# Spreading the second gate over the partitions: a DRAM round trip in place of a diagonal matrix and two fp32 products

### What does this kernel compute?

```python
mod = (_silu(L0_c) @ L0_wmod).reshape(L0_c.shape[0], 6, 1, -1)
sa, ca, ga, sb, cb, gb = (mod[:, 0], mod[:, 1], mod[:, 2], mod[:, 3], mod[:, 4], mod[:, 5])
ga = (2 * (ga >= 0) - 1) * jnp.maximum(jnp.abs(ga), 0.25)
gb = (2 * (gb >= 0) - 1) * jnp.maximum(jnp.abs(gb), 0.25)
h = _layernorm(x, axis=-1) * (1 + ca) + sa
x = x + ga * _L0_attn_ref(h, Wq, Wk, Wv, W_G, W_O)      # retention, 8 heads of 128
h = _layernorm(x, axis=-1) * (1 + cb) + sb
x = x + gb * _L0_ffn_ref(h, W1, b1, phases, w_real, w_imag, W2, b2)
# _L0_ffn_ref: hidden = x @ W1 + b1; act = relu(hidden + amplitude * sin(theta + 0.1 * hidden)); act @ W2 + b2
# a core holds one sequence: S = 2048 rows, D = 1024, feed-forward width 4096
```

### What was edited?

Only the second gate is touched. The column is clamped on VectorE as before, but no diagonal blocks are built, the two fp32 products and the two copies of ScalarE are gone, and so is the place `row` in the rotation of the PSUM banks. Instead SyncE writes the column to 1024 numbers in DRAM behind the first store of the last retention tile, and before its fifth store it waits for that write and loads the row back, broadcast to the 128 partitions. VectorE waits for this load where it waited for the copies, at fk = 27 of the first tile. The first gate keeps its diagonal matrix and its products.

```diff
@@ bank_table
     for fk in range(32):
-        if fk == 9:
-            order += [("row", 0), ("row", 1)]
         order.append(("w1", 0, fk))
@@ build_program
+    gb_h = nc.dram_tensor("gb_scratch", [1, D], F32).ap()
-    diag = [at("diag0", 77824, [128, 8, 128]), at("diag1", 194560, [128, 8, 128])]
+    diag = at("diag0", 77824, [128, 8, 128])
@@ SyncE
                 for g in range(8):
+                    if g == 1:
+                        sync.wait_ge(s_gbc, 1)
+                        sync.dma_start(gb_h.rearrange("o (k p) -> p (o k)", p=128), gb_c[:, :],
+                                       allow_slow_non_contiguous=True
+                                       ).then_inc(s_gbw, 16)
+                    if g == 4:
+                        sync.wait_ge(s_gbw, 16)
+                        sync.dma_start(gb[:, :], gb_h.to_broadcast([128, D])).then_inc(s_gbl, 16)
                     res_store(24 + g)
@@ TensorE
-                def gate_rows(i):
-
-                    tensor.wait_ge(s_diag, i + 1)
-                    if i == 0:
-                        tensor.wait_ge(s_mask, 8)
-                        tensor.wait_ge(s_ktm, 8)
-                        p = [psum[3], psum[4]]
-                    else:
-                        p = [take(("row", half)) for half in range(2)]
+                def gate_rows():
+
+                    tensor.wait_ge(s_diag, 1)
+                    tensor.wait_ge(s_mask, 8)
+                    tensor.wait_ge(s_ktm, 8)
                     for half in range(2):
-                        tensor.matmul(p[half][:, :], ones[:, :], diag[i][:, 4 * half:4 * half + 4, :],
-                                      start=True, stop=True
-                                      ).then_inc(s_rowf if i == 0 else sem_full(("row", half)), 1)
+                        tensor.matmul(psum[3 + half][:, :], ones[:, :], diag[:, 4 * half:4 * half + 4, :],
+                                      start=True, stop=True).then_inc(s_rowf, 1)
...
                             if fk % 8 == 0:
                                 tensor.wait_ge(s_w1[fk // 8], 128)
-                            if fk == 9:
-                                gate_rows(1)
                         p = take(("w1", t, fk))
@@ ScalarE
                         if t == 0:
                             last_tail(fk)
-                        if t == 0 and fk == 9:
-                            gate_copy(1, gb)
                         wait_full(scalar, key)
@@ VectorE
-                def clamp_column(nm, col, dg):
+                def clamp_column(nm, col):
...
-                    after(vector.tensor_mul(col[:, :], sgn_c[:, :], col[:, :]))
-                    vector.tensor_mul(dg[:, :, :], id_bf[:, :].unsqueeze(1).to_broadcast([128, 8, 128]),
-                                      col[:, :].unsqueeze(2).to_broadcast([128, 8, 128])).then_inc(s_diag, 1)
+                    return vector.tensor_mul(col[:, :], sgn_c[:, :], col[:, :])
...
                         if t == 0 and fk == 4:
-                            clamp_column("gb", gb_c, diag[1])
+                            clamp_column("gb", gb_c).then_inc(s_gbc, 1)
...
                         if t == 0 and fk == 27:
                             vector.wait_ge(s_b2, 16)
-                            wait_copied(vector, ("row", 1))
-                            wait_copied(vector, ("row", 0))
+                            vector.wait_ge(s_gbl, 16)
                             vector.tensor_mul(gbb2[:, :], gbb2[:, :], gb[:, :]).then_inc(s_gbb2, 1)
```

More of the change, by code:

```diff
@@ L308, in build_program @@
         s_rowc = sem("s_gate_rows_copied")
+        s_gbc = sem("s_second_gate_clamped")
+        s_gbw = sem("s_second_gate_written")
+        s_gbl = sem("s_second_gate_rows_loaded")
         s_gbb2 = sem("s_gated_b2_ready")
@@ L898, in _ @@
                         if t == 1 and j == 11:
-                            gate_rows(0)
+                            gate_rows()
                         vg(t, j)
@@ L1013, in centre_left, with gate_copy @@
                     op.then_inc(s_wva, 1)
-                def gate_copy(i, dst):
+                def gate_copy():
                     for half in range(2):
[L1017 to L1024, removed]
+                        scalar.wait_ge(s_rowf, half + 1)
+                        scalar.activation(ga[:, half * 512:(half + 1) * 512], psum[3 + half][:, :], AF.Copy
+                                          ).then_inc(s_rowc, 1)
                 def vg_copy(t, j):
@@ L1158, in _ @@
                         if t == 1 and j == 11:
-                            gate_copy(0, ga)
+                            gate_copy()
                         vg_copy(t, j)
@@ L1507, in _ @@
                                     mod_column("ga", k, ga_c)
-                                clamp_column("ga", ga_c, diag[0])
+                                after(clamp_column("ga", ga_c))
+                                vector.tensor_mul(diag[:, :, :],
+                                                  id_bf[:, :].unsqueeze(1).to_broadcast([128, 8, 128]),
+                                                  ga_c[:, :].unsqueeze(2).to_broadcast([128, 8, 128])
+                                                  ).then_inc(s_diag, 1)
                                 ln_stats(from_stream(2), [2, 3])
```

### What did one profiled run look like?

The page is one execution under the profiler, slowest core; times in us unless marked ns, Lnnn a source line. Parts: engine busy times, 40 slices in busy tenths (PEclk is TensorE's granted clock), DMA queues, the critical chain, the costliest instruction groups (busy, mean ns, idle before and its releaser), DMA issues.

```text
span 832.7 us, 13608 instructions; the slowest of 8 cores (825.9 to 832.7 us)
## 1 busy us (share of the span) xinstructions
PE 795.0 (95%) x4156; PEld 379.7 (46%) x4156; DVE 507.7 (61%) x1022; ACT 329.1 (40%) x766; POOL 92.8 (11%) x158
## 2 busy tenths in 40 slices
PE   3889799999999999989999999999999999999998
PEld 2334354455455545543444444444444444444443
DVE  6685559888848776868873157762257822477422
ACT  3465696466637644664231204322023320134000
POOL 5157011010000033112133000000000000000000
PEclk9999899999999999999999999999999999999999
DMA  8999976699477889999999642042220242100121
GB/s 250 238 322 214 242 223 177 124 236 193 111 173 172 177 190 218 214 212 176 226 163 183 111 152 76 30 76 78 78 94 1 69 97 77 63 1 0 45 79 54
DMA packets 79768, 116.94 MB, mean 140 GB/s; under 512 B 39377, under 2 KB 39633, under 8 KB 79698
## 3 DMA queue, kind: packets, MB, share of 16 engines
q1 hardware_dynamic: 60544, 71.32, 32.5%
q0 software_dynamic: 18576, 44.57, 27.5%
q10 hardware_dynamic: 578, 0.18, 0.1%
HBM read 113.95 MB, written 16.78 MB: 157 GB/s over the span
## 4 chain that ended last, share of the span: by engine, by line
PE 80%; DMA 9%; DVE 4%; ACT 2%; issue 2%; SPq 1%; POOL 1%; DVEq 0%; ACTq 0%; POOLq 0%
PE pb L880 27%; PE pb L937 25%; PE pb L757 10%; PE pb L746 8%; PE pb L851 5%; DMA wg<-L_attn_W_G 3%; DMA xres<-L_attn_X 2%; DMA x_scratch<-xres 2%; PE pb L716 1%; DMA wvf<-L_attn_Wv 1%; DMA x<-L_attn_X 1%; DVE wo L1355 1%; ACT junk L1061 1%; PE pb L831 1%; PE pb L815 1%
## 5 line engine op out<-in xcount | busy, mean ns | idle before, releaser
L937 PE MATMUL pb<-hT,w1q 128*128 128x512 bf16 x1024 | 225.5, 381 | 0.1
L880 PE MATMUL pb<-w2q,act 128*128 128x512 bf16 x1024 | 221.7, 379 | 0.0
L1210 ACT ACTIVATE u<-pb,be_c 128x512 bf16<-128x512 f32 x128 | 87.7, 687 | 224.9 <-PE pb L937 219.2
L937 PEld LDWEIGHTS pb<-hT,w1q 128*128 128x128 bf16 x1024 | 100.2, 98 | 121.3 <-issue 3.0
L880 PEld LDWEIGHTS pb<-w2q,act 128*128 128x128 bf16 x1024 | 100.2, 98 | 120.8
L1571 DVE SCALAR_TENSOR_TENSOR t<-u,ap_c,pb 128x512 f32<-128x512 bf16 x128 | 95.5, 746 | 44.5 <-ACT u L1210 43.0
L1599 DVE TENSOR_TENSOR t<-pb,gb 128x512 f32<-128x512 f32 x32 | 22.1, 691 | 149.5 <-PE pb L880 149.5
L1575 DVE TENSOR_SCALAR act<-t,vecs_sb 128x512 bf16<-128x512 f32 x128 | 62.3, 487 | 13.7
L757 PE MATMUL pb<-hT,wq 128*128 128x512 bf16 x256 | 63.2, 392 | 0.2 <-DVE qring L1382 0.2
L757 PE MATMUL pb<-hT,wk 128*128 128x512 bf16 x256 | 60.5, 379 | 0.3
L851 PE MATMUL pb<-wo,gT 128*128 128x512 bf16 x256 | 60.5, 379 | 0.2 <-DVE t L1571 0.2
(11 more groups left out here) (146 smaller groups left out, 816.3 us busy)
## 6 DMA issues: line engine op xcount, KB each, us to landing
row<-wmod_T POOLq DMA_DIRECT2D x32, 512.0 KB, 7.1
slot<-wmod_T SPq DMA_DIRECT2D x16, 512.0 KB, 10.6
xres<-L_attn_X SPq DMA_DIRECT2D x32, 256.0 KB, 6.5
x_scratch<-xres SPq DMA_DIRECT2D x32, 256.0 KB, 5.0
slot<-x_scratch SPq DMA_DIRECT2D x16, 512.0 KB, 5.8
w1q<-L_ffn_W POOLq DMA_DIRECT2D x32, 256.0 KB, 22.3
w2q<-L_ffn_W POOLq DMA_DIRECT2D x32, 256.0 KB, 11.0
xres<-x_scratch SPq DMA_DIRECT2D x32, 256.0 KB, 3.0
```

Source lines behind the costliest of these rows:

```text
L880: mm = tensor.matmul(p[:, :], act[:, fk, c * 128:(c + 1) * 128], w2[fk // 8][:, fk % 8, half * 512:(half + 1) * 512], start=(first and fk ...
L937: mm = tensor.matmul(p[:, :], w1[q][:, dk, f * 128:(f + 1) * 128], hT0[:, dk, :], start=(dk == 0), stop=(dk == 7))
L1210: scalar.activation(u_b[n % 2][:, :], bank(key)[:, :], AF.Sin, bias=be_c[:, fk:fk + 1], scale=0.1).then_inc(s_sin, 1)
```

### How fast was the old version?

| what | before |
|---|---|
| time, median of 3 runs | 838.3 us (832.53 to 840.81) |
| the profiled execution: its time / span of its slowest core | 834.29 us / 832.7 us |
| spans of the 8 cores | 825.9 to 832.7 us |
| granted TensorE clock of the cores, share of full | 0.994 to 0.998 |
| busy: TensorE / VectorE / ScalarE / GpSimd | 795.0 / 507.7 / 329.1 / 92.8 us |
| chain of work that ended last: TensorE / DMA / VectorE / ScalarE | 80% / 9% / 4% / 2% |
| moved by DMA | 116.94 MB, mean 140 GB/s |
| DMA packets under 512 B | 39377 of 79768 |

### What was predicted before the run?

TensorE was taken to bound the kernel around the change, with VectorE behind after the attention tail. A gross gain of 3.3 to 4 us less perhaps 1 us gave 3 us net: 835.3 us, range 829.5 to 841.0.

### Did it help?

New time over old: 1.0222, so slower.

The kernel became slower: 856.08 us, median of 4 runs (854.64 to 856.26), 1.0222 times the time of before, with an interval of 1.019 to 1.0254. The kernel before had a median of 838.3 us over 3 runs here, and of 834.8 and 834.0 us over 12 and 19 runs beside the experiments, so the 3 us that were forecast lie within its own spread.

A forecast was written before the change was run, and what follows sets the result against it.

The forecast's parts named there:

- the price of a small packet: Scattered write of 1,024 four-byte elements on SyncE's queue: some 41 ns a packet, about 2.6 us of the DMA engines.
- The way to the slower side: Write lands late, SyncE waits with last stores behind, second weights come 9 us later: 843 us; over 1% slower 0.07.
- What the removal frees: First feed-forward tile: tenth product starts near 384.3 us instead of 387.65, shorter bank waits follow; gross gain 3.3 to 4 us.
- the gain would stay: Whole kernel: of the gross 3.3 to 4 us perhaps 1 us comes back, leaving a net gain of 3 us.
- the loss at the W2 loads: Delayed stores hold up GpSimd's second-weight loads, whose last quarter has only 2.5 us of slack; perhaps 1 us lost.

### Why was the prediction wrong?

The forecast was 835.3 us, 3 us faster; it came out at 856.1 us, 2.2% slower.

**The main cause is the write of the gate column to DRAM as 1,024 packets of four bytes.** Added alone to the old kernel, with nobody waiting for it before the end and nothing loaded back, it cost 2.5% (1.0254 times the time, 1.0189 to 1.0319). The same 4 KB as 128 packets of 32 bytes (the row then comes back in another order), all else as in the changed kernel, left no difference to the old kernel that the runs resolve (1.0017, 0.9995 to 1.004). While the small write is on its way (31.3 us on the slowest core), the residual loads land after 21 us instead of 7.5, VectorE waits 23.2 us for them, and TensorE 18.1 us for VectorE; some 3.2 us more go to a lowered clock behind the stalls. With the 4.1 us that were saved this is 17.2 of the 17.5 us by which the stage grew.

**The step that failed is the price of a small packet.** The forecast took 41 ns each from the recorded time of 5,034 packets of SyncE's queue, which it read as the transposes' small ones, and came to 2.6 us of the DMA engines for the write. Those packets were not of four bytes: 2.51 MB in 5,034 packets are some 500 bytes each. Run in a stretch where no weights were loading, the write took 10.0 to 19.1 us on the eight cores, 0.16 to 0.30 us per packet on an engine; among the weight loads of the changed kernel it took 29.2 to 35.7 us. Nor is a packet's record in the profile its price: with the write on ScalarE's queue, the small packets' own records filled 2.1% of the engines in 12 us in which the weight queue moved 545 packets, where the old kernel's moved 1,034.

**The way to the slower side was named, but with the wrong link and about a quarter of the size.** It was to be SyncE standing at its wait for the write, with the last stores behind it, and 843 us, 4.7 us over before in place of 17.8. The write was late as described, but SyncE never stood at that wait: on all eight cores the write had landed 0.4 to 2.5 us before SyncE issued the residual load ahead of it. Nor was the wait needed for the loss: without it the old kernel with the write alone lost as much. Nor is it the order within SyncE's queue: with the write moved to ScalarE's queue the kernel was just as slow (1.0247), and on the slowest core SyncE's transfers issued behind it did not start for over 6 us. From then on the three queues moved 148, 124 and 147 packets in 4 us. The Trainium skill, "DMA: Bandwidth & Descriptors", section "Queues, rings and completion order", says that an engine goes round the queues that have work, packet by packet; the nearly equal counts agree.

**What the removal frees was sized rightly.** 3.3 to 4 us was the forecast, for the two products, their bank wait and the diagonal; from the clamp of the gate column to the first output projection the stretch went from 9.15 to 5.04 us, 4.1 us.

**That the gain would stay was wrong as well.** Without the write, with the broadcast load alone, the kernel was as fast as before (1.0013, 0.9993 to 1.0034) and not 3 us faster. One core had the whole gain, a stage from the clamp to the first product with W2 of 55.1 us where all eight had 59.2 to 59.3; on seven TensorE waited 2.3 to 7.8 us for residual additions whose loads were late. The forecast looked for the loss at the W2 loads; it fell mostly on the residual loads, which come before the first product with W2 (two of the eight cores also waited 1.9 and 2.2 us for W2). In the old kernel VectorE already waited up to 7.4 us for residual loads on one core, and TensorE, which had lost time at the gate, waited for none of it. Moving the broadcast load out of their midst left 0.8 to 4.6 us of TensorE's waits on six cores. That speaks for the earlier start itself exposing them, with the weights still loading; how much the load adds to this is not separated.

Whether it is the number of the packets, their size or the order of their addresses, what makes a four-byte write so slow inside the DMA engines, and why SyncE's packets did not start for 6 us beside a write on ScalarE's queue, stays open. All eight cores write at about the same time; one core writing alone was not tried.

### What carries over to other kernels?

Count the packets of a transfer before its bytes: a column written out element by element is a packet for each number, and here it slowed all three queues of the core while it ran. Keep the numbers of a partition side by side, if the row may come back in that other order, or put such a write where the products do not hang on the DMA engines: with no weights loading it cost this kernel nothing that one run shows (836.06 us, against 832.79 to 838.21 us before). The Trainium skill, "DMA: Bandwidth & Descriptors", section "Rules for kernel authors", advises the same for a non-contiguous last dimension, which becomes one descriptor per element; 1,056 more packets under 512 B in the profile of the changed kernel (40433 against 39377) agree. And a wait that is taken away on TensorE is worth only as much as the next engine's loads can follow: look for waits that are hidden behind it, on every core, as the slowest makes the time.

### What did the runs show of the hardware?

- A write of 1,024 packets of four bytes to DRAM took 10.0 to 19.1 us on the eight cores with no weights loading; beside the weight loads it took 15.5 to 36.6 us and 29.2 to 35.7 us from SyncE's queue (added alone, and in the changed kernel) and 36.1 to 40.9 us from ScalarE's. As 128 packets of 32 bytes it took 7.3 to 13.1 us beside them.
- It held up transfers issued ahead of it and on other queues: a residual load issued 0.7 us before it landed after 21.0 us, and with the write on ScalarE's queue no packet of SyncE's queue ran for over 6 us after its first issue (slowest core).
- Beside the small packets those of the weight loads were recorded with 363 ns each in place of 194 ns, and the core's DMA moved 83 GB/s instead of 158 in the same 12 us.
- Behind pauses of 10.3 and 7.8 us TensorE's granted clock was below full (windows of 0.78 and 0.63), and eight products held it for 3.1 and 3.4 us instead of 1.73.
